# Row maxima of causal attention: mask added in DVE's add-and-maximum instead of by an identity matmul

**Trace summary.** The page is one execution under the profiler, slowest core; times in us unless marked ns, Lnnn a source line. Parts: engine busy times, 40 slices in busy tenths (PEclk is TensorE's granted clock), DMA queues, the critical chain, the costliest instruction groups (busy, mean ns, idle before and its releaser), DMA issues.

```text
span 446.6 us, 9051 instructions
## 1 busy us (share of the span) xinstructions
PE 383.9 (86%) x3272; PEld 200.5 (45%) x3273; DVE 285.3 (64%) x597; ACT 251.3 (56%) x506; POOL 120.5 (27%) x149
## 2 busy tenths in 40 slices
PE   0998767868898989993998999989999999998885
PEld 0478323323333433441447888854534334333233
DVE  4786678888778777662663455564589979881001
ACT  1356094336556657772786344364576776767950
POOL 1100353001786860210010000017026626512020
PEclk9999559889989999997999999998999999999996
DMA  8959244610282184158110111129203811101000
GB/s 288 367 202 175 55 88 92 149 35 1 57 187 58 37 185 104 47 122 130 49 47 2 47 47 47 62 81 186 41 7 75 160 19 33 38 0 50 2 25 23
DMA packets 35996, 38.22 MB, mean 86 GB/s; under 512 B 3408, under 2 KB 27608, under 8 KB 35320
## 3 DMA queue, kind: packets, MB, share of 16 engines
q1 hardware_dynamic: 33608, 32.84, 30.6%
q0 software_dynamic: 2048, 4.20, 3.8%
q10 hardware_dynamic: 304, 0.70, 0.5%
HBM read 13.48 MB, written 11.67 MB: 56 GB/s over the span
## 4 chain that ended last, share of the span: by engine, by line
PE 62%; DVE 14%; DMA 9%; issue 5%; SPq 5%; ACT 2%; POOL 2%; POOLq 0%; DVEq 0%; ACTq 0%
PE ps L965 14%; PE ps L1015 11%; PE ps L875 5%; DVE maxima L1307 5%; PE ps L825 5%; DVE maxima L1312 4%; PE ps L885 4%; SPq L434 3%; PE ps L815 3%; PE ps L876 3%; PE ps L816 2%; PE ps L817 2%; DMA xin<-xbuf 2%; DMA xbuf<-x_rows,rows_i 2%; PE ps L942 2%
## 5 line engine op out<-in xcount | busy, mean ns | idle before, releaser
L717 ACT ACTIVATE probs<-ps 128x512 f32<-128x512 f32 (+3 forms) x384 | 176.1, 492 | 107.4 <-PE ps L1015 102.9
L1307 DVE TENSOR_REDUCE maxima<-ps 128x1 f32<-128x1024 f32 (+3 forms) x128 | 128.8, 1022 | 47.3 <-PE ps L878 45.6
L599 POOL TENSOR_SCALAR_AFFINE_SELECT probs<-probs 128x512 f32<-128x512 f32 x64 | 40.7, 637 | 244.1 <-ACT probs L717 241.9
L965 PE MATMUL ps<-probs,v_aug 128*9 128x256 f32 (+2 forms) x1280 | 94.0, 367 | 5.0 <-POOL probs L599 2.6
L1015 PE MATMUL ps<-stack_b 122*128 122x512 f16 (+3 forms) x288 | 85.2, 333 | 0.4 <-ACT probs L717 0.3
L1312 DVE TENSOR_REDUCE maxima<-ps 128x2 f32<-128x256 f32 (+1 forms) x64 | 51.2, 823 | 17.7 <-PE ps L887 17.5
L875 PE MATMUL ps<-stack_b 120*128 120x512 f16 x96 | 37.5, 391 | 10.0 <-DVE maxima L1307 9.6
L661 ACT ACTIVATE silu<-ps,b_e,scales 128x256 f32<-128x256 f32 x48 | 24.4, 559 | 30.1 <-PE ps L817 30.1
L1015 PEld LDWEIGHTS ps<-stack_b 122*128 122x128 f16 x288 | 25.3, 99 | 35.8 <-ACT probs L717 17.8
L1259 DVE SCALAR_TENSOR_TENSOR hid<-ps,b_t,silu 128x256 f32<-128x256 f32 x48 | 21.0, 480 | 29.2 <-PE ps L825 24.4
L965 PEld LDWEIGHTS ps<-probs,v_aug 128*9 128x9 f32 x1280 | 19.4, 88 | 42.7 <-issue 22.5
(11 more groups left out here) (163 smaller groups left out, 465.5 us busy)
## 6 DMA issues: line engine op xcount, KB each, us to landing
stack_b<-rope_s SPq DMA_DIRECT2D x12, 512.0 KB
xbuf<-zeros SPq DMA_DIRECT2D x1, 3072.0 KB, 20.2
stack_b<-rope_s SPq DMA_DIRECT2D x12, 256.0 KB
xin<-xbuf SPq DMA_DIRECT2D x24, 128.0 KB, 2.3
ybuf<-xs SPq DMA_DIRECT2D x6, 512.0 KB, 3.2
raw<-w SPq DMA_DIRECT2D x2, 1024.0 KB, 8.6
qkbuf<-planes SPq DMA_DIRECT2D x2, 1024.0 KB, 5.4
stack_a<-rope_s SPq DMA_DIRECT2D x6, 256.0 KB, 6.7
```

The costliest lines, as they stand in the source:

```text
L599: pool.affine_select(out=p, in_=p, compare_op=ALU.is_ge, fill=0.0, base=0, pattern=[[0, G4], [1, PART]], channel_multiplier=-1).then_inc(m ...
L717: act.activation(probs[:, n % 3, j, at:BANK], bank(sbank[u], at), ACT.Exp, scale=float(EXP_SCALE)).then_inc(exp_done, 1)
L965: mm = pe.matmul(bank(7, a, z, p0=32 * j, p1=32 * j + HD + 1), v_aug[:, tile, G4 * (g % GPB) + j, :], probs[:, n % 3, j, a:z], start=(kt = ...
L1307: ins = dve.tensor_reduce(maxima[:, g % 2, j, i:i + 1], ps[:, b0 * BANK:b0 * BANK + (i + 1) * PART], AX.X, ALU.max)
```

**Old kernel.**

- time, median of 3 executions: 448.76 us (448.74 to 449.0)
- profiled execution: span from first to last instruction: 446.6 us
- PE busy: 383.9 us, 86%
- DVE busy: 285.3 us, 64%
- ACT busy: 251.3 us, 56%
- POOL busy: 120.5 us, 27%
- chain of waits that ended last: PE 62%, DVE 14%, DMA 9%, issue 5%
- mean granted clock of TensorE: 0.946

**Reference program.**

```python
xn = layernorm(x)                                  # x: (2, 1024, 128)
scores = einsum('bqhd,bkhd->bhqk', q, k) + einsum('bqr,bkr->bqk', q_rope, k_rope)[:, None]
scores = scores / sqrt(HD + D_R)
scores = where(causal, -inf, scores)               # keys after the query
w = softmax(scores, axis=-1)                       # row maximum, exp, sum
attn = einsum('bhqk,bkhd->bqhd', w, v) @ W_o
...                                                # top-2 of 8 experts, silu(x W1 + b1) * (x W2 + b2), W3
return x + attn + moe(xn)
```

**Modification.** The identity matmul that added the mask is gone. The mask becomes a strip of 1024 columns in SBUF, zero but for its last 128, and DVE adds the strip's last n columns to n score columns in PSUM, writes the sum back in place and takes the maximum, in one instruction a head. An item of two heads becomes two DVE instructions. The identity in bf16 and a separate tile of zeros go; the zeros that fill a DRAM buffer are read from the strip, and two routing tiles share the memory of a third.

```diff
-        causal = sb("causal", [PART, PART], BF16)
+        causal = sb("causal", [PART, T], BF16)
...
                     pe.matmul(bank(b0), q, stack(slot, (0, QK_ROWS), 1, 0, BANK), start=True, stop=True)
-                    pe.matmul(bank(b0 + 1, 0, end - BANK), q, stack(slot, (0, QK_ROWS), 1, BANK, end),
-                              start=True, stop=False)
-                    mm = pe.matmul(bank(b0 + 1, end - BANK - PART, end - BANK), identb[:, :], causal[:, :],
-                                   start=False, stop=True)
+                    mm = pe.matmul(bank(b0 + 1, 0, end - BANK), q, stack(slot, (0, QK_ROWS), 1, BANK, end),
+                                   start=True, stop=True)
...
-                        pe.matmul(bank(b0 + k, 0, end), stack(slot, (0, QK_ROWS), 0, i * PART, end),
-                                  stack(slot, (0, QK_ROWS), 1, 0, end), start=True, stop=False)
-                        mm = pe.matmul(bank(b0 + k, end - PART, end), identb[:, :], causal[:, :],
-                                       start=False, stop=True)
+                        mm = pe.matmul(bank(b0 + k, 0, end), stack(slot, (0, QK_ROWS), 0, i * PART, end),
+                                       stack(slot, (0, QK_ROWS), 1, 0, end), start=True, stop=True)
...
+            def masked_max(g, j, i, b0):
+                n = (i + 1) * PART
+                scores = ps[:, b0 * BANK:b0 * BANK + n]
+                return dve.tensor_tensor_reduce(out=scores, in0=scores,
+                                                in1=causal[:, T - n:T], scale=1.0, scalar=NEG, op0=ALU.add,
+                                                op1=ALU.max, accum_out=maxima[:, g % 2, j, i:i + 1])
...
-                    ins = dve.tensor_reduce(maxima[:, g % 2, j, i:i + 1],
-                                            ps[:, b0 * BANK:b0 * BANK + (i + 1) * PART], AX.X, ALU.max)
+                    ins = masked_max(g, j, i, b0)
...
-                    pair = ps[:, b0 * BANK:(b0 + 2) * BANK].rearrange("p (k n) -> p k n", k=2)
-                    ins = dve.tensor_reduce(maxima[:, g % 2, j:j + 2, i], pair[:, :, 0:(i + 1) * PART], AX.X, ALU.max)
+                    step(masked_max(g, j, i, b0))
+                    ins = masked_max(g, j + 1, i, b0 + 1)
```

More of the change, by code:

```diff
@@ L242, in build @@
         identh = sb("identh", [PART, PART], F16)
-        identb = sb("identb", [PART, PART], BF16)
-        causal = sb("causal", [PART, PART], BF16)
+        causal = sb("causal", [PART, T], BF16)
         before = sb("before", [PART, PART], F16)
         ones_h = sb("ones_h", [PART, PART], F16)
-        zeros = sb("zeros", [PART, 2 * D], F16)
         v_aug = sb("v_aug", [PART, NT, NH, HD + 1], F32)
@@ L277, in build @@
         logit = sb("logit", [PART, NT, E], F32)
-        top = sb("top", [PART, NT, 8], F32)
-        topi = sb("topi", [PART, NT, 8], U32)
+        picked = sb("picked", [PART, TOPK, NT, E], F32)
+        top, topi = picked[:, 0], picked[:, 1].bitcast(U32)
         topf = sb("topf", [PART, NT, 8], F32)
@@ L284, in build @@
         pos = sb("pos", [PART, NT, E], F32)
-        picked = sb("picked", [PART, TOPK, NT, E], F32)
         rows_f = sb("rows_f", [PART, TOPK, NT], F32)
@@ L420, in _ @@
             sp.dma_start(xbuf.rearrange("(q p) d -> p q d", p=PART),
-                         zeros[:, :].unsqueeze(1).broadcast_to([PART, SLOTS * SH, 2 * D])).then_inc(filled, 16)
+                         causal[:, 0:2 * D].bitcast(F16).unsqueeze(1).broadcast_to([PART, SLOTS * SH, 2 * D])
+                         ).then_inc(filled, 16)
             def load_group(g):
@@ L527, in _ @@
             pool.memset(identf[:, :], 0.0).then_inc(pool_chain, 1)
-            pool.memset(causal[:, :], 0.0).then_inc(pool_chain, 1)
+            pool.memset(causal[:, :], 0.0).then_inc(zeros_ready, 1)
             pool.wait_ge(pool_chain, 1)
@@ L533, in _ @@
             pool.tensor_copy(identh[:, :], identf[:, :]).then_inc(pool_const, 1)
-            pool.tensor_copy(identb[:, :], identf[:, :]).then_inc(pool_const, 1)
-            pool.memset(zeros[:, :], 0.0).then_inc(zeros_ready, 1)
             pool.wait_ge(amax_done, 3)
@@ L539, in _ @@
                                       ).then_inc(amax_red, 1)
-            pool.wait_ge(pool_chain, 2)
-            pool.affine_select(out=causal[:, :], in_=causal[:, :], compare_op=ALU.is_ge, fill=NEG, base=0,
+            pool.wait_ge(zeros_ready, 1)
+            last = causal[:, T - PART:T]
+            pool.affine_select(out=last, in_=last, compare_op=ALU.is_ge, fill=NEG, base=0,
                                pattern=[[-1, PART]], channel_multiplier=1).then_inc(pool_const, 1)
@@ L544, in _ @@
             pool.memset(ones_h[:, :], 1.0).then_inc(pool_chain, 1)
-            pool.wait_ge(pool_chain, 3)
+            pool.wait_ge(pool_chain, 2)
             pool.affine_select(out=before[:, :], in_=ones_h[:, :], compare_op=ALU.is_ge, fill=0.0, base=-1,
@@ L734, in _ @@
         def _(pe):
-            pe.wait_ge(pool_const, 3)
+            pe.wait_ge(pool_const, 2)
             for b in range(B):
@@ L802, in _ @@
             pe.wait_ge(rope_done, B)
-            pe.wait_ge(pool_const, 6)
+            pe.wait_ge(pool_const, 5)
             pe.wait_ge(logit_done, 1)
```

**Estimate beforehand.** The prediction took PE as the late groups' limit before and DVE after the change. Three late groups at 9 us, the first maxima about 4 and the first batch 1 or 2 summed to +14 us: 463 us, between 447 and 482.

**Effect.** Change in run time: +0.66%.

The changed kernel takes 452.11 us (448.78 to 455.15) beside 449.32 us for the kernel before on the same chips: ratio 1.0066, 95% interval 1.0042 to 1.0090. It is slower by 0.66%, some 3.0 us; forecast were 14.

A forecast was written before the change was run, and what follows sets the result against it.

The forecast's parts named there:

- 150 ns more for each of a group's 32 instructions: DVE's fused instructions: estimated extra cost of each, 58 ns at least, some 215 if the accumulator write-out costs like another small instruction.
- 1.2 us of splitting: Two-head items on DVE: splitting them adds 64 instruction costs of about 155 ns, 9.9 us in all or 1.2 a group.
- The price of the split: Two-head items on DVE: each added instruction costs about 155 ns beside its columns, at 1.04 ns a column.
- The model of one balance a group: Late group: PE falls to some 31 us, DVE rises from 28.7 to 34.7 and passes it.
- from 33 to 36 us: Late group's time, with about 1 us of unavoidable waiting; three such groups give 9 us.
- a way to a faster kernel, 443 us: Fused instruction costs only 58 ns, DVE reaches 31.8 us a group, six groups gain 1 us each; faster by over 0.2%: 0.13.
- The first group's maxima, forecast at +4 us: First group's maxima, where DVE leads PE 15.8 to 14.6 us, stand ahead of everything and add about 4 us.
- The first batch, forecast at 1 or 2: Groups of the first batch, with more idle DVE time, add 1 or 2 us.
- 256 matmuls at 0.06 us each: PE loses 256 mask matmuls; the next matmul starts 0.06 us after one, so a group's 32 give back about 1.9 us.
- the prediction's own rule: Late group: its time is the busier engine's, DVE's 34.7 us against PE's 31, plus about 1 us of unavoidable waiting.
- The oversized term: DVE's estimated 150 ns more for each of a group's 32 instructions, with splitting 6 us a group.

**Why the prediction had the direction right and the size wrong.**

**Main cause.** The change makes DVE's work longer in the part of a group where items of two heads are reduced, and there DVE becomes the engine that the others wait for. One reduction took both heads; now there are two fused instructions, and a pair holds DVE 120 to 165 ns longer, 8 to 10 us over 64 pairs. With the mask matmuls left out and the plain reductions kept, the kernel took 443.99 us (ratio to the kernel before 0.9889): PE's relief is worth 5.0 us. With DVE's fused instructions put in their place, which is the changed kernel, it took 452.11 at nearly the same mean clock (0.929 and 0.925 in the median): DVE's part costs some 8 us, and +3.0 is what is left. The cost lies in the two-head items. The fused instruction on those alone, with every mask matmul kept, took 454.35 us beside 448.82 (1.0137), and on the one-head items alone, masks kept, 450.92 beside 448.78 (1.0018, 0.9983 to 1.0054). About the same DVE time made of a plain split and useless small instructions, without a fused one, took 455.50 us (1.0143).

**The step that failed: the term "150 ns more for each of a group's 32 instructions".** It summed 58 ns, taken from another two-input instruction, and an estimate for the accumulator's write-out of the size of a small instruction. Measured from start to start, the fused instruction holds DVE 7 or 8 ns longer than a plain reduction (1149 against 1142 ns at 1024 columns, 750 against 742 at 640), and the accumulator's read overlaps with what follows: it lengthens an instruction directly behind by 33 to 90 ns, most often by 33 to 40, and costs nothing that shows when DVE waits next. With 1.2 us of splitting the forecast was 6 us of DVE a group, 48 in all; DVE's busy time rose by 14.1 us, 1.8 a group. In the stretch from 342 to 375 us DVE came to 30.1 us and not 34.7.

**The price of the split was wrong too.** The prediction put an instruction at 155 ns beside its columns and charged all of that for the second instruction of a pair. Neighbours overlap by some 85 ns, and a plain split costs a pair about 57 ns; done alone it took 449.90 us beside 448.78 (ratio 1.0012, 0.9977 to 1.0048), no difference that can be told. The fused pair's cost came to about 155 all the same (at 256 columns a head), because the two accumulator reads and the fused instruction's own few ns add most of the rest. The Trainium skill, "Vector Engine (DVE) Microarchitecture Reference", section "Measured stream behaviour on trn2", gives 1.0417 ns a column and about 75 ns an instruction after queue overlap; the trace agrees in the slope (198 ns at 128 columns and 598 at 512) and shows 65 ns for the rest.

**The model of one balance a group failed too.** The prediction compared PE's and DVE's busy time over a whole group and took the larger. A group has two parts, and they change in opposite ways. The two-head part of the sixth group (from its first exponential to its 13th; busy time and count of PE, its weight loads, DVE, ACT and POOL, then the clock and DMA), before:

```profile
337.39:345.76 8.37, 8.12 (x81) 3.87 (x78) 7.62 (x14) 5.87 (x15) 5.12 (x8) 1.00 0.37 84
```

and after:

```profile
338.64:347.59 8.95, 7.64 (x67) 2.89 (x65) 8.43 (x37) 5.94 (x15) 5.32 (x8) 1.00 0.40 86
```

Before, PE was the busier there, 8.12 of 8.37 us against DVE's 7.62, but with little to spare on either. After, DVE is, 8.43 of 8.95 us, and PE, with 14 matmuls fewer, waits. Leaving the mask matmuls out with the plain reductions kept shortened this part by only 0.25 us, and the dearer pairs with every mask kept lengthened it by 0.64. In the one-head items PE is the limit (23.53 of 24.31 us before, DVE 20.76) and gains. A late group lost 0.58 us in the first part and won 0.63 in the second, so the late groups did not go from 33 to 36 us but stayed (108.8 us for three before, 107.7 after; in the first of the three the clock had also fallen for 3 us before and did not after). The prediction also named a way to a faster kernel, 443 us, if the fused instruction cost only 58 ns and DVE came to 31.8 us in the stretch from 342 to 375 us. Both conditions were met and more (8 ns and the read, 30.1 us), and the time was still not 443 us, since DVE's cost falls on the part that it now limits.

**The first group's maxima, forecast at +4 us, cost nothing**: the first exponential starts at 65.97 us after and 66.01 before. DVE started 0.6 us earlier there (46.16 us against 46.77), 0.4 by a DMA that landed sooner and the rest because no mask matmul stood ahead of the first item, and between the items it had idle time to spare. The first batch, forecast at 1 or 2, lost 2.4 in the profiled execution; 1.4 of that came from a small DMA store that landed 2 us later. The store was slow (2.2 to 3.4 us) in the traces of all three kernels without the mask matmuls of the two-head items, the one that gained 5.0 us among them, and took 1.35 us in the seven others, so it seems to come with the change. If it does so in every execution, up to 1.4 of the 3.0 us are its, on PE's side of the account, which without it would be worth more than 5.0; why the store is slow is not shown.

**What was right, and what was luck.** Work did move from an engine with little slack to one with not much more, and PE's relief was real, though the 256 matmuls at 0.06 us each (15 us) brought 5.0. That the sum would be positive was in part luck: by the prediction's own rule, the larger of the two engines' times plus 1 us of waiting, the measured 30.7 and 30.1 us would have made the late stretch shorter, under 32 us in place of 33, and the kernel faster. The oversized term hid that the rule was too coarse.

**The clock does not decide the sign of either part; its share of the sizes is open.** The mean granted clock fell from 0.946 to 0.930 with the change. With the mask matmuls alone removed it was 0.929, and the kernel was 5.0 us faster; with useless DVE work and every mask matmul kept it was 0.932, and it was 6.4 us slower. It fell alike in kernels that went faster and slower. Yet a lower clock goes with a longer time: the executions of the kernel before took 448.3 us in the median at a mean clock of 0.947 or more, and 451.3 at 0.942 or less. In the trace with the fused pairs and every mask kept, the span was 5.8 us longer than before. The two-head parts of the second to the seventh group, in which the time at the lower level is as before, make up 3.3 of them. Another 1.4 lie behind the last exponential, where no maxima are made, and the clock reads 0.61 there in place of 0.74. No run held the clock.

The change on the one-head items alone, 445.97 us (ratio 0.9919), keeps a gain without the loss; on the two-head items alone it is 453.17 us (1.0088).

**What to carry to other kernels.**

Price a DVE instruction from start to start of neighbours, not by its listed duration: here the duration holds some 85 ns that the next instruction overlaps, and a listed accumulator read of 140 ns costs 33 to 40 as a rule. Before work moves between two engines that are both near full, cut the loop into the parts where each of them is the limit, and make the move only in the part where the relieved engine is: the same edit won 3.6 us on one kind of item and lost 4.0 on the other. An instruction that takes several slices at once is worth keeping if what replaces it is dear: two plain reductions for one cost 57 ns a pair and no time that can be told, two fused ones up to 165 ns and 6.1 us.

**What the runs showed of the hardware.**

- DVE's fused add-and-maximum from PSUM in place, with a bf16 operand in SBUF, ran at the plain reduction's pace: 1149 against 1142 ns at 1024 columns, from start to start.
- It is two instructions on DVE, 256 accumulator reads in the profile for 256 fused ones. The Trainium skill, "VectorE: DVE Perf Modes", section "Two Vector instructions with no wait between them", says that an operation that also writes out its accumulator is two; the trace agrees. Here the read starts with the instruction behind it and lengthens that one by about 33 ns (330 against 298 ns at 128 columns).
- TensorE's granted clock stood at its lower level (0.50) between 80 and 88 us in the changed kernel, and read 0.93 there before. Between 74 and 78 us, ahead of the fall, PE was busy 0.62 of 4 us after and 1.54 before. Before:

```profile
80.00:88.00 8.00, 6.70 (x61) 2.79 (x62) 7.15 (x11) 2.83 (x6) 0.63 (x1) 0.93 0.81 174
```

After:

```profile
80.00:88.00 8.00, 7.08 (x34) 1.83 (x33) 7.25 (x27) 1.15 (x3) 0.64 (x1) 0.50 0.60 130
```

With every mask matmul kept, and DVE's pairs made longer by a plain split and useless small instructions:

```profile
80.00:88.00 8.00, 7.67 (x44) 3.09 (x43) 7.30 (x26) 1.15 (x3) 0.63 (x1) 0.50 0.71 154
```

The longer pairs alone do not explain it: the stretch reads 0.55 with the mask matmuls left out and the plain reductions kept, and 0.85 with the fused pairs and every mask kept. What brings it about is not shown.
